# Reordering the prologue of a four-layer mixture kernel, with two more dummy matmuls

## The diff under test

Eight dummy matmuls in place of six run on a zeroed tile before the first real product. SyncE issues the last two pieces of the mixing weights and the second half of the mask ahead of sample 0's x. ScalarE, in the first tile of sample 0, splits the third tile's weights before it stores the mixed input back in `x`; in the prologue it copies out bank 3 before it splits x. VectorE, in the prologue, masks quarter 2 before it takes the first rest of x, and it normalises the routing weights behind tile 1 of the last sample in the SwiGLU layer, where it was tile 0.

```diff
-WARMING = 6
+WARMING = 8
...
             load_mix_w(3)
+            load_mix_w(4)
+            load_mix_w(5)
+            load_mask(1)
             for c in range(CT):
                 sp.dma_start(x[:, 0, c, :], x_in[0, :, c, :]).then_inc(x0_landed[c], 16)
-            load_mask(1)
-            load_mix_w(4)
-            load_mix_w(5)
...
                     split_hidden(layer, b, j)
-                    if layer == SWIGLU and is_at(b, 0) and j == 0:
-                        for c in range(CT):
-                            keep_first_input(c)
                     coming = ahead(layer, b, parity, j, 2)
                     if coming and not is_shared(coming[0], coming[3]):
                         split_weights(*coming)
                     elif coming and is_at(coming[1], 0):
                         split_shared(coming[3] // 3)
+                    if layer == SWIGLU and is_at(b, 0) and j == 0:
+                        for c in range(CT):
+                            keep_first_input(c)
...
             first_mix_w(0)
             copy_own(2)
+            copy_own(3)
             first_mix_x(0)
             first_mix_x(1)
-            copy_own(3)
             copy_own(4)
...
-                    if layer == SWIGLU and is_at(b, LAST) and j == 0:
+                    if layer == SWIGLU and is_at(b, LAST) and j == 1:
                         normalise()
...
             first_mix_w(0)
-            first_mix_x(0)
             dve.wait_ge(mask_landed[1], 16)
             mask_first(2)
+            first_mix_x(0)
             first_mix_x(1)
             mask_first(3)
```

## The computation

```python
w_bot = einsum('bg,got->bot', y, weight * mask[None])     # y = cond_8; every sample mixes its own matrix
x = x + einsum('bnt,bot->bno', x, w_bot) + bias           # layer 0
e = argmax(cond_8); h = silu(x @ W_up[e].T + b_up[e]) * (x @ W_gate[e].T + b_gate[e])
x = x + h @ W_down[e].T + b_down[e]                       # layer 1, hidden width 512
w, sel = top_k(softmax(cond_8), 2); w = w / w.sum()       # layer 2, hidden width 1024
x = x + sum_k w_k * mlp(x, expert sel_k) + mlp(x, shared) # mlp: (gelu(x @ gate) * (x @ up)) @ down
x = x + x @ W_base.T + b_base + 2 * lora(x, cond_8)       # layer 3
```

## The kernel as it stood

| | |
|---|---|
| median of 3 runs | 984.06 us (984.04 to 984.43) |
| the profiled execution | 984.81 us, span 982.2 us |
| TensorE busy | 976.7 us, 99% of the span |
| VectorE, ScalarE busy | 584.3 us (59%), 452.7 us (46%) |
| granted TensorE clock | 1.00 in the profile's columns in every stretch of the first 960 us |
| DMA, first 40 us | close to full until 30 us, 26 GB/s from 1 to 2 us, then 190 to 419 GB/s |
| sample 0's x, two loads of 256 KB | 6.0 us from issue to landing, issued from 3.92 us |
| TensorE idle from 20 to 25 us, 140 to 180 us | 0.23 us, 0.07 us |

### Its profile

The page is one execution under the profiler, slowest core; times in us unless marked ns, Lnnn a source line. Parts: engine busy times, 40 slices in busy tenths (PEclk is TensorE's granted clock), DMA queues, the critical chain, the costliest instruction groups (busy, mean ns, idle before and its releaser), DMA issues.

```text
span 982.2 us, 11828 instructions
## 1 busy us (share of the span) xinstructions
PE 976.7 (99%) x4324; PEld 808.5 (82%) x4324; DVE 584.3 (59%) x834; ACT 452.7 (46%) x715; POOL 0.2 (0%) x4
## 2 busy tenths in 40 slices
PE   9999999999999999999999999999999999999998
PEld 7888888888888888888888888888888888888886
DVE  5887877776555555555555555555455555555554
ACT  5555555454444444344444444444444434444442
POOL 0000000000000000000000000000000000000000
PEclk9999999999999999999999999999999999999999
DMA  9522222222212111211112211111211122121101
GB/s 345 208 96 86 76 97 85 83 91 73 89 65 85 65 65 65 86 65 65 64 62 81 67 69 56 65 64 65 86 65 65 65 86 64 65 65 65 33 1 43
DMA packets 18102, 78.21 MB, mean 80 GB/s; under 512 B 3072, under 2 KB 3968, under 8 KB 18048
## 3 DMA queue, kind: packets, MB, share of 16 engines
q1 hardware_dynamic: 17904, 77.45, 22.9%
q10 hardware_dynamic: 144, 0.05, 0.0%
HBM read 73.29 MB, written 4.19 MB: 79 GB/s over the span
## 4 chain that ended last, share of the span: by engine, by line
PE 98%; DVE 1%; ACT 0%; DMA 0%; issue 0%
PE ps_first L368 10%; PE ps_out L368 10%; PE ps_second L370 10%; PE ps_first L370 10%; PE ps_first L369 10%; PE ps_out L370 10%; PE ps_out L369 10%; PE ps_second L369 10%; PE ps_second L368 10%; PE ps_mix L368 2%; PE ps_mix L370 2%; PE ps_mix L369 2%; PE ps_first L467 1%; DMA params<-params_in 0%; PE ps_mix L474 0%; DVE hidden L891 0%
## 5 line engine op out<-in xcount | busy, mean ns | idle before, releaser
L675 ACT ACTIVATE hidden_hi<-hidden 128x512 fp32r<-128x512 f32 x224 | 141.7, 632 | 337.6 <-DVE hidden L887 201.6
L808 DVE TENSOR_TENSOR hidden_lo<-hidden,hidden_hi 128x512 fp32r<-128x512 f32 x224 | 155.1, 692 | 156.5 <-ACT hidden_hi L675 156.5
L887 DVE SCALAR_TENSOR_TENSOR hidden<-ps_second,top_w,gated 128x512 f32<-128x512 f32 x128 | 96.0, 750 | 160.3 <-PE ps_second L370 159.2
L666 ACT ACTIVATE gated<-ps_first 128x512 f32<-128x512 f32 x192 | 114.7, 597 | 158.8 <-PE ps_first L370 158.8
L808 DVE TENSOR_TENSOR ring_lo<-raw,ring_hi 128x768 fp32r<-128x768 f32 (+1 forms) x162 | 153.3, 947 | 6.3 <-ACT ring_hi L643 0.6
L643 ACT ACTIVATE ring_hi<-raw 128x768 fp32r<-128x768 f32 x159 | 132.3, 832 | 0.0
L368 PE MATMUL ps_out<-hidden_hi,ring_hi 128*128 128x512 f32 x320 | 124.6, 389 | 0.1
L369 PE MATMUL ps_out<-hidden_lo,ring_hi 128*128 128x512 f32 x320 | 124.5, 389 | 0.0
L370 PE MATMUL ps_out<-hidden_hi,ring_lo 128*128 128x512 f32 x320 | 124.5, 389 | 0.0
L368 PE MATMUL ps_first<-xs_hi,ring_hi 128*128 128x512 f32 x318 | 123.9, 390 | 0.2 <-DVE ring_lo L808 0.2
L369 PE MATMUL ps_first<-xs_lo,ring_hi 128*128 128x512 f32 x318 | 123.7, 389 | 0.0
(11 more groups left out here) (125 smaller groups left out, 1240.4 us busy)
## 6 DMA issues: line engine op xcount, KB each, us to landing
raw<-geglu_w_in SPq DMA_DIRECT2D x64, 768.0 KB, 4.3
raw<-swiglu_w_in SPq DMA_DIRECT2D x15, 768.0 KB, 4.4
out<-x SPq DMA_DIRECT2D x7, 512.0 KB, 2.9
raw<-shared_w_in SPq DMA_DIRECT2D x4, 768.0 KB, 4.3
x<-x_in SPq DMA_DIRECT2D x1, 2560.0 KB, 13.3
raw<-mix_w_in SPq DMA_DIRECT2D x4, 256.0 KB, 4.9
raw<-mix_w_in SPq DMA_DIRECT2D x2, 512.0 KB, 5.6
x<-x_in SPq DMA_DIRECT2D x2, 512.0 KB, 8.1
```

What stands on the lines that cost most here:

```text
L666: act.activation(gated[:, j % 2, :], ps_first[:, j % 2, :], ACT.Gelu_apprx_tanh)\
L675: act.activation(hidden_hi[:, j % 2, :], hidden[:, j % 2, :], ACT.Copy).then_inc(hid_hi_done, 1)
L808: return dve.tensor_tensor(out_lo, whole, hi.bitcast(F32), ALU.subtract)
L887: last = dve.scalar_tensor_tensor(out=to, in0=second, scalar=top_w[:, b, k:k + 1], in1=gate, op0=ALU.mult, op1=ALU.mult)
```

## Expected

TensorE is busy for 99% of the span, so only time it loses or spends slowly can be won: start 0.7, third tile 0.4, normalising 0.3 us. 984.06 - 0.7 - 0.4 - 0.3 = 982.7 us, range 981.6 to 984.1.

## Timing with the edit

Run time stayed within half a per cent, down by 0.16%.

The changed kernel takes 982.36 us, median of 20 runs (982.04 to 983.31). The kernel before, timed beside it, takes 984.05 us (983.14 to 984.95, 20 runs). The ratio is 0.9984 with a 95% interval of 0.9977 to 0.9990: the medians lie 1.7 us apart, and by the ratio the time is 0.16% less.

A forecast was written before the change was run, and what follows sets the result against it.

The forecast's parts named there:

- Full speed near 5.5 us: Kernel start: two more dummies fill TensorE's idle 0.77 us, bringing full speed from about 8.9 us to near 5.5 us.
- some fourteen pieces: First real products on TensorE: some fourteen pieces gain 0.12 us each at full speed, so the products end 1.6 us earlier.
- How much of the 1.6 us arrives: Second half of the first mix: starts near 14.7 us instead of 15.46 us, leaving 0.7 us of the 1.6 us.
- the landing of the first expert tile near 13.3 us: Prologue: tile issued at 7.74 us needs 5.6 us; its 0.84 us ScalarE copy stands ahead of the second weight split.
- The third tile's split ahead of keeping the first input: Third tile: TensorE's weight loads sat idle 0.65 us, 0.39 us beyond usual spacing; the move wins 0.4 us.
- Normalising one tile later: Middle of the kernel: normalising moves away from the one 0.5 us wait for hidden_lo, winning up to 0.3 us.
- x behind the mixing weights: Prologue loads: x, now behind all mixing weights, lands late and holds the first mix by some 0.5 us.
- that side: Strongest way to a slower result: clock rises no earlier, dummies cost 0.15 us, x holds the first mix; 984.6 us.

## Afterwards

### Why the prediction was right, and which of its terms were off

Forecast was 982.7 us, within 0.2% of the 984.06 us before; measured was 982.36 us, 0.16% less than the kernel before timed beside it.

**The main cause** is the idle time of 0.77 us between the six dummy matmuls and the first real product. It delayed TensorE's full speed, and two more dummies close it. With the dummies alone the kernel took 983.41 us, against 984.27 us beside it: 0.9 us of the whole 1.7 us. With the rest of the change and only six dummies it took 983.49 us, which is again 0.9 us less of a gain when each kernel is set against the kernel before of its own session (0.78 and 1.69 us). With eight dummies and an idle time of 0.59 us put in front of the last two it took 983.94 us, part of that because the real products start 0.96 us later there. The step from 421 ns to 275 ns a record (every 213 ns, then every 112 ns) came at 8.55, 8.94 and 10.57 us in the three traced executions with a gap, and at 4.18, 5.03, 5.37, 6.38 and 7.02 us in the five without one. So the closed gap brings the gain, and not eight dummies wherever they lie. A run with more dummies and the gap kept at its length, or with none at all, wasn't made.

**Full speed near 5.5 us.** The forecast put it there, and it came at 5.03 us in the profiled execution. With the moment ranging from 4.18 to 7.02 us among kernels whose TensorE work is the same, that it came so near is in part luck. The forecast let some fourteen pieces gain 0.12 us each; the traces show some seventeen that gained 0.10 us each and a start 0.13 us earlier, less some 0.4 us at 8.79 us, where TensorE waited for mixing weights, a wait that the forecast had left out. The products ended 1.6 us earlier, as forecast (first mix from 13.95 to 12.39 us), because these differences cancel.

**How much of the 1.6 us arrives.** Forecast was 0.7 us, and this is the term that was mis-sized: the second half of the first mix moved from 15.46 to 14.24 us, 1.22 us. The step that failed was the landing of the first expert tile near 13.3 us, issue plus 5.6 us, "whatever the order". That 5.6 us is a median over two loads, and the tile concerned is the first of the two. It landed at 13.17 us in the kernel before and at 12.87 us in the changed one, 5.0 us after its issue at 7.87 us, and its copy on ScalarE began at 12.89 us. What the forecast didn't have is that x held the second half just as much. It landed at 11.23 us. From there one chain runs over ScalarE, which came free at 13.74 us, and one over two rests and a mask on VectorE, which was done at 13.75 us; both end at ScalarE's split of the second weights. In the three traces with the new order of loads and no gap, the second half starts 3.0 us behind x's landing each time (x at 11.23, 11.29 and 11.66 us, second half at 14.24, 14.29 and 14.65 us). In the two with the old order, it starts at 14.30 and 14.48 us for another reason: there TensorE reached the second half without a stop, and its last quarter of mixing products had begun right behind the landing of its weights, at 11.06 and 11.18 us. With either order the loads set a limit, which is why full speed anywhere from 4.18 to 7.02 us moves the second half so little. With a gap it starts at 15.46, 15.47 and 16.04 us.

**What a pair of executions says.** The two traces differ by 1.8 us in span (982.25 and 980.47 us), and 1.22 us of it lie before the second half of the mix; the medians differ by 1.69 us. The traced execution of before took 984.81 us, 0.8 us above its median, but 2.6 us of it lie outside the span, against 2.0 us in most runs. By its span of 982.2 us it is a typical one: 48 other executions of that kernel have spans from 981.1 to 983.0 us with a median of 982.3 us. The kernel before ranges over 1.8 us in time and the changed one over 1.3 us; the dummies alone over 0.6 us. That the fast executions of a kernel with a gap are those in which full speed comes early all the same is likely (six dummies gave three runs near 982.45 us), but no such execution was traced.

**The third tile's split ahead of keeping the first input.** Forecast 0.4 us. The third tile's products start 1.57 us earlier (24.48 and 22.91 us), and 1.57 - 1.22 = 0.35 us. With both jobs in the sample loops put back where they were, the wait there is back, at 0.7 us.

**Normalising one tile later.** Forecast up to 0.3 us; the traces give 0.24 us. Dummies and both of these moves together took 982.85 us, 0.56 us under the dummies alone, where the traces give 0.35 + 0.24 = 0.59 us.

**x behind the mixing weights.** The forecast named it as a danger of 0.5 us for the first mix. (Its sum for that side, 984.06 + 0.15 + 0.5, gives 984.7 us and not the 984.6 stated.) The first mix started without a wait for x at 12.39 us, but x now heads the chains that end at 14.24 us, and that wait costs the second half 0.37 us: it starts 0.60 us after its neighbour, where 0.23 us is usual. In the execution in which x landed 0.4 us later, the second half started 0.4 us later too, at 14.65 us. What the new order of loads and of ScalarE's and VectorE's first jobs brings in all is between 0.1 and 0.5 us, from the medians of four kernels; set against the kernel before of the same session it is near 0.2 us.

### What to carry to other kernels

Let dummy matmuls reach without a gap to the first real ones: with 0.6 to 0.8 us of idle time in between, full speed came at 8.55 us or later in every trace, and without it at 7.02 us or earlier. The extra two cost little, since TensorE would have idled: with them alone the first product started at 4.73 us, as before, and in the changed kernel, where the mixer was done at 4.37 us, at 4.60 us, at most 0.2 us late. Read the clock from the lengths of single matmul records, and compare the span of a traced execution with those of many runs before it is taken for the typical one: where a step moves by up to 2.8 us between executions of the same TensorE work, two traces measure that as well as the change. Once the step comes early, ask which loads and which second engine set the next start, as more speed ahead of that point turns into waits.

### What the runs showed of the hardware

The granted clock in the profile's stretches is 1.00 even where each record takes 421 ns instead of 275 ns, from 1.03 us to 8.94 us in the kernel before. That column didn't show the lower level here; the lengths did. The trace behind the column has its first record of the clock at 9.07 us in the kernel before and at 5.18 us in the changed one, both of the full clock, and the column counts the time ahead of it as 1.00. In the eight traces that first record lies 0.07 to 0.25 us behind the start of the matmul record of in-between length, so the two agree on the step. The Trainium skill warns in "TensorE: Matmul & The Clock Gate", Part 1, "Seeing it yourself", that the clock events in a trace have been seen to be unreliable. Here the events were right, and only the column misleads.

Two kernels with the same TensorE instructions, whose real work started at 4.73 and 4.64 us, reached full speed at 8.94 and 10.57 us, 1.6 us apart. By the Trainium skill, "TensorE: Matmul & The Clock Gate", section "Part 1: The HAM clock gate", the monitor behind the clock runs freely and doesn't start with the kernel, so the same kernel steps up at different moments; the page puts that at about half a microsecond to either side. The traces agree that the moment wanders. It wandered further than the page says, behind a gap and without one, where it ranged from 4.18 to 7.02 us.

The first load's landing wanders too: the mixer, which waits for it, started at 4.08 to 4.39 us in these executions, 0.3 us apart with the same instructions ahead of it.
